# The last three tiles of a recommendation-model kernel in a written-out order, with the last tile's row copies split by quadrant and its first layer open in four banks

### What is the reference?

```python
e = stack([tbl_f[ids[:, f]] for f in range(26)], axis=1)      # 2048 x 26 x 128
sd = einsum('bfd,bd->bf', e, dense)
ss = einsum('bfd,bgd->bfg', e, e)
pairs = ss[:, iu, ju]                                         # upper triangle, 325 of them
h = concatenate([dense, sd, pairs, dense], axis=1)            # 607 columns
h = maximum(h @ W_top1 + b_top1, 0)                           # 512
h = maximum(h @ W_top2 + b_top2, 0)                           # 256
y = h @ W_top3                                                # 1
```

### Which lines change?

The order of tiles 13, 14 and 15 is no longer made by the general rule but written out in `ending()`. In tile 13, two pick steps stand behind each of the first three bursts, and all the rest behind the fourth, the turns of tile 14 among it. Tile 14's bursts have only parts of layer 1 of tiles 12 and 13 between them, and the turns of tile 15 stand behind the fourth burst, between the layers of tiles 12 to 14. Tile 15's bursts follow each other with nothing between them. The last tile's rows come in two fills of 12 and 14 features; the features in the lower two quadrants of the partitions are copied by ACT, those in the upper two by DVE. Its first layer stays open in four PSUM banks (`wide_ps`): the dense part, and then the three chunks of pairs as each is copied; its activations are shared between ACT and DVE.

```diff
+    G = len(GROUPS)
+    LAST = TILES - 1
+    assert GROUPS[-3:] == [2, 1, 1]
+    for g, e in enumerate(g_last[:G - 3]):
 
         after[e + 1, 0] += rows_of(g)[:2]
-        soon = e + 2 == TILES - 1
-        after[e + 1, 1] += rows_of(g)[2:] + (pairs_of(g)[:1] if soon else [])
-        after[e + 1, 2] += pairs_of(g)[1:] if soon else pairs_of(g)[:1]
-        after[e + 1, 3] += [] if soon else pairs_of(g)[1:]
+        after[e + 1, 1] += rows_of(g)[2:]
+        after[e + 1, 2] += pairs_of(g)[:1]
+        after[e + 1, 3] += pairs_of(g)[1:]
+        if g == G - 4:
+            break
         layers = layer1_of(g) + layer2_of(g) + layer3_of(g)
         start, end = BURSTS * (e + 2), BURSTS * (g_last[g + 1] + 1) + 2
-        if soon:
-            start, end = BURSTS * (e + 2) - 2, BURSTS * (e + 2)
-        if e + 4 == TILES - 1:
-            end = BURSTS * (e + 3)
         for n, part in enumerate(layers):
-            t, i = divmod(start + (end - start) * n // len(layers), BURSTS)
-            if t < TILES:
-                after[t, i].append(part)
-            else:
-                late[part[0]].append(part)
-    g = len(GROUPS) - 1
-    before[TILES] = (mixed(late["layer1"], rows_of(g)) + mixed(late["layer2"], pairs_of(g))
-                     + mixed(late["layer3"], layer1_of(g)) + layer2_of(g) + layer3_of(g))
+            after[divmod(start + (end - start) * n // len(layers), BURSTS)].append(part)
+    LAST_FILLS = [range(0, 12), range(12, C)]
+    LAST_ON_DVE = [f for f in range(C) if f % J >= J // 2]
+    def last_copied(c):
+        features = [f for f in range(C) if first_pair[f] < (c + 1) * PC]
+        on_dve = sum(f in LAST_ON_DVE for f in features)
+        return on_dve, len(features) - on_dve
+    def ending():
+        left = [("pick", LAST - 2, s) for s in range(steps_after(LAST - 3, BURSTS - 1), STEPS)]
+        taken = [0]
+        def some(n):
+            taken[0] += n
+            return left[taken[0] - n:taken[0]]
+        def placed(first):
+            done = left[min(taken[0], len(left)) - 1][2] + 1
+            return range(first, sum(steps_to[u + 1] <= done for u in range(units_to[BLOCKS - 1], UNITS)))
+        a, b, c = G - 4, G - 3, G - 2
+        rows_b, pairs_b, l1_a, l2_a = rows_of(b), pairs_of(b), layer1_of(a), layer2_of(a)
+        rows_c, pairs_c, l1_b, l2_b, l2_c = rows_of(c), pairs_of(c), layer1_of(b), layer2_of(b), layer2_of(c)
+        turn = lambda t, g: [("turn", t, g)] if g < len(members[t]) else []
+        place = lambda t, which: [("place", t, which)]
+        out = {(LAST - 2, i): some(2) for i in range(BURSTS - 1)}
+        x = some(1) + l1_a[:1] + rows_b[:1] + some(2) + rows_b[1:2] + l1_a[1:2] + turn(LAST - 1, 0)
+        x += rows_b[2:3] + some(2) + rows_b[3:] + l1_a[2:3] + some(1) + turn(LAST - 1, 1) + l1_a[3:] + some(2)
+        x += pairs_b[:1] + some(1) + l2_a[:1] + pairs_b[1:2] + some(2) + turn(LAST - 1, 2)
+        early = placed(0)
+        x += place(LAST - 1, early) + l2_a[1:] + pairs_b[2:] + some(2) + turn(LAST - 1, 3) + layer3_of(a)
+        x += left[taken[0]:]
+        taken[0] = len(left)
+        x += place(LAST - 1, placed(len(early))) + turn(LAST - 1, 4)
+        out[LAST - 2, BURSTS - 1] = x
+        for i in range(BURSTS - 1):
+            out[LAST - 1, i] = l1_b[i:i + 1]
+        x = turn(LAST, 0) + place(LAST, range(UNITS - units_to[BLOCKS - 1])) + l1_b[3:] + rows_c[:1] + l2_b[:1]
+        x += rows_c[1:2] + l2_b[1:] + rows_c[2:] + turn(LAST, 1) + layer3_of(b) + pairs_c[:2] + turn(LAST, 2)
+        x += pairs_c[2:] + layer1_of(c) + turn(LAST, 3) + l2_c + turn(LAST, 4)
+        out[LAST - 1, BURSTS - 1] = x
+        g = G - 1
+        for i in range(BURSTS):
+            out[LAST, i] = []
+        tail = [("wide1", g, 0)] + layer3_of(c) + [("last_rows", g, k) for k in range(2)] + [("wide1", g, 1)]
+        for k in range(CH):
+            tail += [("last_pairs", g, k), ("wide1", g, k + 2)]
+        return out, tail + layer2_of(g) + layer3_of(g)
+    END, before[TILES] = ending()
...
     def between(t, i):
+        if (t, i) in END:
+            return END[t, i]
...
+        last_pairs_ps = [turn_ps, mlp_ps[use_at["layer3", G - 2, 0] % 2 ^ 1], mlp_ps[use_at["layer3", G - 2, 0] % 2]]
+        wide_ps = [pick_ps[0], pick_ps[1], gram_ps[0], gram_ps[1]]
+        def last_bank(k):
+            return (use_at["layer3", G - 2, 0] + 1 + k) % 2
...
     def layer2(g, m):
...
-                    wait_taken(pe, use_at["layer1", g, k])
+                    if g < G - 1:
+                        wait_taken(pe, use_at["layer1", g, k])
+                    elif k % 2:
+                        pe.wait_ge(wide_dve, k // 2 + 1)
+                    else:
+                        pe.wait_ge(wide_act, k // 2 + 1)
...
+            def wide1(g, part):
+                if part == 0:
+                    pe.wait_ge(pick_taken, UNITS)
+                    pe.wait_ge(turn_taken, group_at[LAST] + 1)
+                    pe.wait_ge(gram_taken, 2 * TILES - 1)
+                if part >= 2:
+                    pe.wait_ge(last_pairs_taken, part - 1)
+                for m in [range(M1 - 1), range(M1 - 1, M1)][part] if part < 2 else range(M1):
+                    if part < 2:
+                        nc.tensor.matmul(wide_ps[m][:, 0:P], w1_dense[:, m * P:(m + 1) * P], dense_col[:, g % 3, 0, :],
+                                         start=True, stop=False)
+                    else:
+                        c = part - 2
+                        mm = nc.tensor.matmul(wide_ps[m][:, 0:P], w1_pairs[0:PC, c, m * P:(m + 1) * P],
+                                              pairs_col[0:PC, c, 0, :, :].rearrange("p j q -> p (j q)"),
+                                              start=False, stop=(c == CH - 1))
+                        if c == CH - 1:
+                            mm.then_inc(wide_full, 1)
+            def last_rows(g, k):
+                if k == 0:
+                    pe.wait_ge(gram_taken, 2 * TILES)
+                b = last_bank(k)
+                wait_taken(pe, use_at["layer3", G - 2, 0] - 1 + k)
+                for i, f in enumerate(LAST_FILLS[k][::J]):
+                    n = min(J, LAST_FILLS[k][-1] + 1 - f)
+                    mm = nc.tensor.transpose(mlp_ps[b][0:n * QUAD, i * P:(i + 1) * P],
+                                             gram[:, f * QUAD:(f + n) * QUAD], ident[:, :])
+                mm.then_inc(last_rows_full, 1)
+            def last_pairs(g, c):
+                on_dve, on_act = last_copied(c)
+                pe.wait_ge(last_rows_dve, on_dve)
+                pe.wait_ge(last_rows_act, on_act)
+                for j in range(J):
+                    mm = nc.tensor.transpose(last_pairs_ps[c][0:PC, j * QUAD:(j + 1) * QUAD],
+                                             pairs_row[0:QUAD, j, c * PC:(c + 1) * PC], ident[0:QUAD, 0:QUAD])
+                mm.then_inc(last_pairs_full, 1)
...
+        def take_last_rows(eng, copy, copied, k, features):
+            b = last_bank(k)
+            eng.wait_ge(last_rows_full, k + 1)
+            for f in features:
+                i, n = divmod(f - LAST_FILLS[k][0], J)
+                src = mlp_ps[b][n * QUAD:(n + 1) * QUAD, i * P:(i + 1) * P].rearrange("p (j v) -> p j v", j=J)
+                copy(pairs_row[0:QUAD, :, first_pair[f]:first_pair[f] + C - f], src[:, :, f:C]).then_inc(copied, 1)
...
+            def last_rows(g, k):
+                take_last_rows(dve, nc.vector.tensor_copy, last_rows_dve, k,
+                               [f for f in LAST_FILLS[k] if f in LAST_ON_DVE])
+            def last_pairs(g, c):
+                dve.wait_ge(last_pairs_full, c + 1)
+                nc.vector.tensor_copy(pairs_col[0:PC, c, 0, :, :].rearrange("p j q -> p (j q)"),
+                                      last_pairs_ps[c][0:PC, 0:P]).then_inc(last_pairs_taken, 1)
+            def wide1(g, part):
+                if part == CH + 1:
+                    for m in range(1, M1, 2):
+                        dve.wait_ge(wide_full, m + 1)
+                        nc.vector.tensor_scalar(h1[:, m, 0:P], wide_ps[m][:, 0:P], b1_sb[:, m:m + 1], 0.0,
+                                                ALU.add, ALU.max).then_inc(wide_dve, 1)
...
             for t in range(TILES):
                 do_share(before[t])
                 for i in range(BURSTS):
+                    if t >= LAST - 2 and (i + 1) % (BURSTS // 2) == 0:
+                        take_products(t, i // (BURSTS // 2))
                     do_share(between(t, i))
-                    if (i + 1) % (BURSTS // 2) == 0:
+                    if t < LAST - 2 and (i + 1) % (BURSTS // 2) == 0:
                         take_products(t, i // (BURSTS // 2))
...
+            def wide1(g, part):
+                if part == CH + 1:
+                    for m in range(0, M1, 2):
+                        act.wait_ge(wide_full, m + 1)
+                        nc.scalar.activation(h1[:, m, 0:P], wide_ps[m][:, 0:P], ACT.Relu,
```

(41 more changed lines are left out.)

### Where does the old version spend its time?

The page is one execution under the profiler, slowest core; times in us unless marked ns, Lnnn a source line. Parts: engine busy times, 40 slices in busy tenths (PEclk is TensorE's granted clock), DMA queues, the critical chain, the costliest instruction groups (busy, mean ns, idle before and its releaser), DMA issues.

```text
span 416.3 us, 13820 instructions
## 1 busy us (share of the span) xinstructions
PE 361.5 (87%) x6165; PEld 327.9 (79%) x6165; DVE 215.1 (52%) x306; ACT 180.8 (43%) x498; POOL 273.2 (66%) x296
## 2 busy tenths in 40 slices
PE   0858878859999599999999699999999999499686
PEld 0857767748999589898998689998989899377676
DVE  3899655754455363577366344576457721200320
ACT  3595524351355424372436224372437244613432
POOL 3777777777777777777777777777777777710000
PEclk9999989998999899999999599999999999859789
DMA  7997745442333332323233342435252222200000
GB/s 197 244 245 202 131 84 114 102 88 56 80 85 85 77 90 57 99 67 100 63 89 81 77 90 64 98 68 100 60 92 76 53 58 55 54 19 2 3 0 1
DMA packets 24079, 35.41 MB, mean 85 GB/s; under 512 B 6927, under 2 KB 17807, under 8 KB 24022
## 3 DMA queue, kind: packets, MB, share of 16 engines
q0 software_dynamic: 9216, 18.89, 17.4%
q1 hardware_dynamic: 14344, 14.12, 17.2%
q10 hardware_dynamic: 462, 1.54, 1.4%
HBM read 34.52 MB, written 0.01 MB: 83 GB/s over the span
## 4 chain that ended last, share of the span: by engine, by line
POOL 52%; PE 23%; issue 18%; DMA 4%; ACT 2%; DVE 1%; POOLq 0%
POOL rows_in L414 52%; PE mlp_ps L520 5%; PE pick_ps L453 3%; DMA rows_in<-tbl,ids_sb 3%; PE pick_ps L455 3%; PE turn_ps L436 3%; PE gram_ps L472 3%; PE mlp_ps L501 2%; PE mlp_ps L531 2%; PE mlp_ps L516 2%; DMA ids_sb<-ids 1%; ACT pairs_row L574 1%; PE mlp_ps L489 1%; DVE pairs_row L574 0%; PE mlp_ps L542 0%
## 5 line engine op out<-in xcount | busy, mean ns | idle before, releaser
L414 POOL DMA_INDIRECT rows_in<-tbl,ids_sb x288 | 272.3, 946 | 92.3 <-issue 86.2
L603 DVE TENSOR_TENSOR hots<-id_rows,row_of 125x1024 fp32r<-125x1024 int32 (+1 forms) x136 | 159.6, 1188 | 122.3 <-PE pick_ps L455 120.1
L453 PE MATMUL pick_ps<-hots,tab_hi 125*128 125x256 f32 x528 | 158.6, 328 | 16.7 <-DVE hots L603 16.2
L455 PE MATMUL pick_ps<-hots,tab_lo 125*128 125x256 f32 x528 | 139.9, 292 | 0.0
L453 PEld LDWEIGHTS pick_ps<-hots,tab_hi 125*128 125x128 f32 x528 | 105.7, 200 | 20.5 <-issue 17.1
L455 PEld LDWEIGHTS pick_ps<-hots,tab_lo 125*128 125x128 f32 x528 | 106.2, 201 | 0.9
L714 ACT COPY vecs<-turn_ps 128x128 f32<-128x128 f32 (+3 forms) x128 | 60.2, 536 | 49.4 <-PE turn_ps L436 48.9
L436 PE MATMUL turn_ps<-ident,rows_in 128*128 128x128 f32 x304 | 52.2, 294 | 24.1 <-DMA rows_in<-tbl,ids_sb 22.7
L472 PE MATMUL gram_ps<-vecs 128*26 128x26 f32 x4096 | 53.3, 192 | 5.5 <-issue 4.0
L472 PEld LDWEIGHTS gram_ps<-vecs 128*26 128x26 f32 x4096 | 44.4, 104 | 16.5 <-issue 7.1
L436 PEld LDWEIGHTS turn_ps<-ident,rows_in 128*128 128x128 f32 x304 | 34.0, 146 | 28.1 <-DMA rows_in<-tbl,ids_sb 24.3
(11 more groups left out here) (35 smaller groups left out, 165.2 us busy)
## 6 DMA issues: line engine op xcount, KB each, us to landing
id_rows<-id_columns SPq DMA_DIRECT2D x32, 256.0 KB, 5.1
rows_in<-tbl,ids_sb POOLq DMA_INDIRECT x288
rows_in<-dense SPq DMA_DIRECT2D x16, 64.0 KB
vecs<-tbl SPq DMA_DIRECT2D x2, 448.0 KB
w_pairs<-W_top SPq DMA_DIRECT2D x3, 234.0 KB
w_pairs<-tbl SPq DMA_DIRECT2D x1, 560.0 KB
w_sb<-W_top SPq DMA_DIRECT2D x1, 512.0 KB
hidden<-tbl ACTq DMA_DIRECT2D x1, 448.0 KB
```

What stands on the lines that cost most here:

```text
L414: nc.gpsimd.indirect_dma_start(rows_in[:, k % E_RING, i, :], None, tables[f], bass.IndirectOffsetOnAxis(ap=ids_sb[:, t * F + f:t * F + f + ...
L453: nc.tensor.matmul(out, tab_hi[0:KR, chunk_at[i] + c, :], hots[0:KR, a % HOT_RING, k, :], start=(c == 0), stop=False)
L455: mm = nc.tensor.matmul(out, tab_lo[0:KR, chunk_at[i] + c, :], hots[0:KR, a % HOT_RING, k, :], start=False, stop=(c == chunks[i] - 1))
L603: nc.vector.tensor_tensor(hots[0:KR, a % HOT_RING, 0:w, :], id_rows[0:KR, u % ID_RING, at:at + WIDE].unsqueeze(1).to_broadcast([KR, w, WIDE]),
```

### What were the times without the change?

| | us |
|---|---|
| median of 3 runs | 417.75 (416.6 to 418.24) |
| the profiled execution, its own time | 418.36 |
| its span in the trace | 416.3 |
| TensorE (PE) busy | 361.5 (87%) |
| DVE busy | 215.1 (52%) |
| ACT busy | 180.8 (43%) |
| POOL busy | 273.2 (66%) |

### Did it help?

Run time went up by 0.63%.

The kernel with the change took 420.48 us (median of 22 runs), the kernel before 418.14 us (22 runs): a ratio of 1.0063, 95% interval 1.0038 to 1.0087. It is slower by about 0.6%, where 3% less was forecast. Some executions fall in a slower state of the chip; the medians count them, the ratios and their intervals do not.

The account below looks back on a forecast made before the run. After about 350 us TensorE's fixed order was taken to set the end. From 355 us, 38.6 us work, 6.5 and 2.5 idle and 1.5 clock gave a 404 us span against 416.3, so 405.5 us, range 400 to 412.

Parts of the forecast that it names:

- TensorE stood still for tile 15's gathers: Transposes of tile 15's third and fourth gather groups wait 1.99 and 3.03 us, with ready work of tiles 12 to 14 behind.
- the work stays as it is: From 355 us to the end, TensorE's work is about 38.6 us at full clock, only reordered by the change.
- The way to a slower kernel: Tile 14's transposes over ten us late hold GpSimd's last gathers until about 380 us; end 420 us; chance of slower 0.03.
- the sum: From 355 us on: 355 + 38.6 work + 6.5 and 2.5 idle + 1.5 clock = 404 us of span, against 416.3.
- the removed wait: TensorE's wait for tile 15's last gathers; predicted to go because the last gather lands before TensorE asks for it.
- idle in the last tile's chain: Tile 15's product copy, row copies, pair copies, activations and final store leave TensorE idle some 6.5 us.
- small waits: Remaining short TensorE waits from 355 us to the end, outside the last tile's own chain: about 2.5 us.
- lost to the half clock: From 355 us to the end, about 1.5 us still go to the lower clock, against about 7.8 us before.
- the long wait for the gathers: Tile 15's gather waits, followed by granted clock 0.54 and 0.69; removing them was to remove most of the low clock.

### Why was the prediction wrong?

The main cause: TensorE's half clock did not go away, it moved into the last tile's chain, and new waits took the place of the old. From the first product of tile 13 to the end TensorE was granted half its clock for about 20 us before and about 20 us after; it was idle for 14.9 us before and 15.5 us after; its work at full clock was the same, 64.5 and 64.7 us. With products that nobody reads in TensorE's longer waits from tile 14's layers on, and nothing else changed, the half clock in that stretch was zero and the kernel took 414.3 us instead of 420.5: 0.8% faster than the kernel before, instead of 0.6% slower.

What the prediction had right. It said that TensorE stood still for tile 15's gathers with other work queued behind them, and that this wait, 5.0 us, would go: in the profile after it is gone, each of those transposes stands without an idle time ahead. It said that the work stays as it is: it did. The way to a slower kernel that it named, that late turns of tile 14 would hold back GpSimd's gathers and the kernel would end at 420 us, did not happen: the gathers end at 366 us in both kernels, and that 420 us is near the measured time is chance.

The step that failed is what the sum left for idle time and for the clock behind the removed wait:

| us | allowed | measured |
|---|---|---|
| idle in the last tile's chain | 6.5 | 4.5 |
| other idle time, "small waits" (measured: 8.8 us ahead of tile 15's products, 2.3 us in them) | 2.5 | 11.1 |
| lost to the half clock | 1.5 | 9.3 |

The allowance ran from 355 us on, with none ahead of it; the measured column runs from tile 13's first product. The last tile's chain is here what stands behind tile 15's last product: 21.02 us, with TensorE busy for 16.56 us. Its idle time was allowed for well enough; the other two terms were too small by 16.4 us.

- The clock. 1.5 us were allowed, 9.3 us were lost (18.6 us of busy time at half clock). The prediction took the half clock for a result of the long wait for the gathers. But the kernel before already showed a second stretch, 6.83 us at 0.50 from 391 us on, behind tile 15's products, and after 365 us TensorE had had no wait over 1.01 us there. The change puts tile 15's 256 small products in a row and leaves nothing else to do between them. TensorE was idle for 0.82 us ahead of them and for 2.33 us in them, and from 400.15 us the clock was 0.50 for 17.07 us, almost to the end. With the waits filled the chain behind these products took 15.25 us instead of 21.02 us. The Trainium skill ("TensorE: Matmul & The Clock Gate", section "Terms") puts the penalty of the half clock at half of the time throttled. By that, 17.07 us would cost an estimated 8.5 us; the trace agrees in direction, but the chain was only 5.8 us shorter at full clock, with six unread products in it, and the measurement decides. Part of the chain is copies that took the same time at either clock: DVE's copies of the last tile's rows 2.89 us.
- The small waits. From tile 13's first product to tile 15's first TensorE was idle for 8.8 us (5.08 us of it before tile 14's products start). The new order puts the row copies of tiles 12 and 13 between the layer 1 parts of tiles 10 and 11, through the same two banks, and ACT does both: TensorE waited 1.10 and 1.46 us for ACT's copies, ACT 2.09 us for TensorE's products. With those rows put back between tile 14's bursts the idle time before tile 14's products fell from 5.1 to 2.0 us and the kernel took 418.4 us (ratio 1.0019, 0.9986 to 1.0052). Another 1.47 and 0.82 us are waits for ACT's copy of a tile's last turn, which the new order puts right before the products.
- The hole in the products. 2.33 us of "issue" (idle time in which the engine waited for nothing that the profile shows) was not in the sum at all, though the profile before has 1.4 us of it on the same line. The trace has two packets of the instruction queue between 394 and 400 us, and the hole stands behind 182 of the 256 products in two other runs of the new order too (2.09 us with the order alone, 1.93 us with the rows put back). With one large product between the bursts it shrank to 0.39 us or less. That fits instructions that come in more slowly than these small products use them up; it was not shown apart.

What remains open: with the half clock gone and the rows put back the kernel took 412.8 us, not 405.5. In that run TensorE is idle for 7.1 us from tile 13 on, less than the 9.0 us that the sum allowed, and loses nothing to the clock; but it is busy for 74.5 us, where the work of the kernel is 64.7 us. The other 9.8 us are the unread products as far as they do not overlap with the work. So the forecast's idle time and clock were reached only at the price of other work, and no run shows whether they can be had without it. Nor do the runs say what each half of the change is worth at full clock: the new order alone took 421.2 us and the last tile's new form alone 421.0 us, both with 20 us or more at half clock.

### What carries over to other kernels?

When a wait is removed, weigh the engine's remaining time in three parts, work at full clock, loss to the half clock and idle, before and after: a reorder that moves a wait can move the half clock with it, here to the end of the kernel, where little work was left to fill the gaps. An order written out by hand needs each piece checked for the buffer that it shares with its neighbours and for the engine that empties that buffer, not only for when its data is there. A gap can be tested cheaply: fill it with work that nobody reads, and see whether what follows runs faster.

### What did the runs show of the hardware?

The clock fell without a long wait: in the kernel after no idle time of TensorE in the 20 us ahead of the fall at 400.15 us is over 2.33 us, and the engine was busy for 7.09 of the 10.24 us before it. With one unread product ahead of each of tile 15's four bursts, and none elsewhere, the clock did not stay up to the end: 6.8 us at half stood among tile 14's layers, and 6.8 us in the chain. With unread products in the longer waits from there to the end there was none.

Unread work can pay: fourteen products with 12.2 us of TensorE busy time made the kernel 6 us faster (420.5 to 414.3 us).

The copies did not follow TensorE's clock: DVE's twelve row copies of the last tile took 2.89 us beside TensorE at half clock and at full clock, while 16 instructions of layer 2 took 3.46 and 2.02 us.
